# A derived tile's probabilities added into its two child tiles on VectorE

### What does this kernel compute?

```python
g_x = psp(conv1x1(x, g_w, g_b))            # 128 x 725, means over windows of 64, 16, 8 and 4 steps
phi = g_x
theta = conv1x1(x, theta_w, theta_b)       # 128 x 1600
f = einsum('bnc,bcs->bns', theta, phi)     # 1600 x 725 scores
f = softmax(f, axis=-2)                    # over the 1600 positions n
y = einsum('bns,bsc->bnc', f, g_perm)      # 1600 x 128, the second product
y = softmax(y, axis=-2)
z = conv1x1(y, W_w, W_b) + x
out = relu(batch_norm(z))
```

### Which lines change?

The derived tile no longer enters the second product. Its pooled position j has the g entry that is half the sum of the g entries of tiles 0 and 1 in row j. So its probabilities, times 0.5 and times the ratio of the child's softmax sum to its own, are added into the unscaled exponentials of tiles 0 and 1 (`merge`: two instructions of 121x800 for each half of the columns). The second product then runs over five tiles, in parts (2, 3), (4), (0, 1), and for the last image (0, 1), (2, 3), (4). The two places where VectorE adds the scores of tiles 0 and 1 become one instruction that adds, halves and takes the maximum; the maximum over 1600 columns and its halving become one over two values. The scaling of gT for the derived tile goes. TensorE's and VectorE's lists are reordered around it.

```diff
@@ -35,12 +36,14 @@
     ST = -(-S // P)
     SR = -(-S // ST)
     SP = ST * SR
-    GT = 2
-    GC = ST // GT
+    LOTS = ((0, 1), (2, 3), (4,), (5,))
+    Y_PARTS = ((2, 3), (4,), (0, 1))
+    LAST_Y_PARTS = ((0, 1), (2, 3), (4,))
+    GC = len(Y_PARTS)
     GROUPS = NC * GC
     BY_CHUNKS = (0, 3)
     BANK = 512
-    assert CW <= BANK and N == NC * CW and ST == GC * GT
+    assert CW <= BANK and N == NC * CW
...
@@ -272,15 +277,16 @@
             return GROUPS * b + (LAST_ORDER if b == LAST else IN_ORDER).index((c, GC - 1)) + 1
-        def lot_tiles(lot):
-
-            return range(GT * lot, GT * lot + GT)
-
-        def wait_probs(engine, b, lot):
-
-            engine.wait_ge(probs_ready, 2 * (MADE * b + min(lot_tiles(lot)[-1] + 1, MADE)))
-            if DERIVED in lot_tiles(lot):
-                engine.wait_ge(derived_probs_ready, 2 * (b + 1))
+        def y_part(b, q):
+            return (LAST_Y_PARTS if b == LAST else Y_PARTS)[q]
+
+        def sum_order(b):
+
+            return (0, 3, 1, 2) if b == LAST else (0, 1, 2, 3)
+
+        def sums_through(b, lot):
+
+            return len(LOTS) * b + sum_order(b).index(lot) + 1
         block = ctx.enter_context(nc.Block())
...
@@ -529,15 +535,20 @@
                 if b < LAST and c >= 2 and q == 0:
                     pe.wait_ge(y_saved, 4 * b + c - 1)
+                tiles = y_part(b, q)
                 if c == 0:
-                    wait_probs(pe, b, q)
-                    pe.wait_ge(gT_scaled_ready, GC * b + q + 1)
+                    lot = [t in tiles for t in range(ST)].index(True) // 2
+                    pe.wait_ge(gT_scaled_ready, GC * b + lot + 1)
+                if 0 in tiles and c % 2 == 0:
+
+                    pe.wait_ge(merged, 4 * b + 2 * (c // 2 + 1))
                 dst = y_chunk_ps(b, c)
-                for t in lot_tiles(q):
+                for t in tiles:
                     mm = nc.tensor.matmul(dst, gT_scaled[0:SR, t * P:(t + 1) * P], probs[0:SR, b % 2, t, chunk(c)],
-                                          start=(t == 0), stop=(t == ST - 1))
+                                          start=(q == 0 and t == tiles[0]),
+                                          stop=(q == GC - 1 and t == tiles[-1]))
                 mm.then_inc(group_used, 1)
             def y_groups(b, groups):
...
@@ -648,21 +659,21 @@
                 y_group(p - 1, 0)
                 out_part(p - 2, 3)
                 y_group(p - 1, 1)
+                y_group(p - 1, 2)
                 scores(p, 1)
-                y_group(p - 1, 2)
                 y_group(p - 1, 3)
                 y_group(p - 1, 4)
                 y_group(p - 1, 5)
+                y_group(p - 1, 6)
                 scores(p, 2)
-                y_group(p - 1, 6)
                 y_group(p - 1, 7)
                 y_group(p - 1, 8)
+                y_group(p - 1, 9)
                 scores(p, 3)
-                y_group(p - 1, 9)
                 y_group(p - 1, 10)
                 y_group(p - 1, 11)
+                next_g(p + 1)
                 scores(p, 4)
-                next_g(p + 1)
                 next_theta(p + 1, 0)
                 next_theta(p + 1, 1)
                 out_part(p - 1, 0)
...
@@ -784,7 +795,7 @@
                 act.wait_ge(derived_max_ready, b + 1)
                 for half in range(2):
                     sums = probs[0:SR, b % 2, DERIVED, chunk(2 * half, 2)]
-                    nc.scalar.activation(sums, sums, ACT.Exp, bias=neg_max[0:SR, DERIVED:DERIVED + 1], scale=0.5,
+                    nc.scalar.activation(sums, sums, ACT.Exp, bias=neg_max[0:SR, DERIVED:DERIVED + 1],
                                          accum_out=zhalf[0:SR, half, DERIVED:DERIVED + 1]
                                          ).then_inc(derived_probs_ready, 1)
...
@@ -934,8 +945,10 @@
                 def derive(half):
-                    nc.vector.tensor_tensor(derived_sums(b, half), score_units(b, 1)[half][0:SR, :, 0:CW],
-                                            derived_sums(b, half), ALU.add).then_inc(derived_ready, 1)
+                    nc.vector.tensor_tensor_reduce(
+                        derived_sums(b, half), score_units(b, 1)[half][0:SR, :, 0:CW], derived_sums(b, half),
+                        scale=0.5, scalar=LEAST, op0=ALU.add, op1=ALU.max,
+                        accum_out=derived_half_max[0:SR, half:half + 1]).then_inc(derived_ready, 1)
                 half_maximum(0)
                 if t == 1:
...
@@ -950,14 +963,8 @@
             def derived_maximum(b):
                 dve.wait_ge(derived_ready, 2 * (b + 1))
-                if b > 0:
-
-                    dve.wait_ge(derived_max_ready, b)
-                nc.vector.tensor_reduce(derived_max[0:SR, 0:1], probs[0:SR, b % 2, DERIVED, :], AX.X, ALU.max,
-                                        negate=True).then_inc(derived_max_step, 1)
-                dve.wait_ge(derived_max_step, b + 1)
-                nc.vector.tensor_scalar(neg_max[0:SR, DERIVED:DERIVED + 1], derived_max[0:SR, 0:1], 0.5, None,
-                                        ALU.mult).then_inc(derived_max_ready, 1)
+                nc.vector.tensor_reduce(neg_max[0:SR, DERIVED:DERIVED + 1], derived_half_max[0:SR, :], AX.X, ALU.max,
+                                        negate=True).then_inc(derived_max_ready, 1)
             def save_y(b, c):
...
@@ -998,24 +1005,43 @@
             def sum_halves(b, lot):
-                wait_probs(dve, b, lot)
-                span = slice(lot_tiles(lot)[0], lot_tiles(lot)[-1] + 1)
+                if lot == 3:
+                    dve.wait_ge(derived_probs_ready, 2 * (b + 1))
+                else:
+                    dve.wait_ge(probs_ready, 2 * (MADE * b + LOTS[lot][-1] + 1))
+                span = slice(LOTS[lot][0], LOTS[lot][-1] + 1)
                 nc.vector.tensor_tensor(zsum[0:SR, span], zhalf[0:SR, 0, span], zhalf[0:SR, 1, span],
                                         ALU.add).then_inc(zsum_ready, 1)
             def invert_sums(b, lot):
-                span = slice(lot_tiles(lot)[0], lot_tiles(lot)[-1] + 1)
-                dve.wait_ge(zsum_ready, GC * b + lot + 1)
+                span = slice(LOTS[lot][0], LOTS[lot][-1] + 1)
+                dve.wait_ge(zsum_ready, sums_through(b, lot))
                 nc.vector.reciprocal(zinv[0:SR, span], zsum[0:SR, span]).then_inc(zinv_ready, 1)
+            def merge_ratio(b):
+
+                dve.wait_ge(zinv_ready, sums_through(b, 3))
+                nc.vector.tensor_scalar(ratio[0:SR, :], zsum[0:SR, 0:2], zinv[0:SR, DERIVED:DERIVED + 1], 0.5,
+                                        ALU.mult, ALU.mult).then_inc(ratio_ready, 1)
+
+            def merge(b, half):
+
+                dve.wait_ge(ratio_ready, b + 1)
+                cols = chunk(2 * half, 2)
+                for t in range(2):
+                    nc.vector.scalar_tensor_tensor(
+                        out=probs[0:SR, b % 2, t, cols], in0=probs[0:SR, b % 2, DERIVED, cols],
+                        scalar=ratio[0:SR, t:t + 1], in1=probs[0:SR, b % 2, t, cols],
+                        op0=ALU.mult, op1=ALU.add).then_inc(merged, 1)
+
             def scale_gT(b, lot):
                 dve.wait_ge(gT_saved, b + 1)
-                dve.wait_ge(zinv_ready, GC * b + lot + 1)
+                dve.wait_ge(zinv_ready, sums_through(b, lot))
                 if b > 0:
                     dve.wait_ge(group_used, GROUPS * b)
-                for t in lot_tiles(lot):
+                for t in LOTS[lot]:
                     cols = slice(t * P, (t + 1) * P)
                     last = nc.vector.tensor_scalar(gT_scaled[0:SR, cols], gT[0:SR, b % 2, cols],
                                                    zinv[0:SR, t:t + 1], None, ALU.mult)
...
@@ -1147,34 +1173,49 @@
                 sum_halves(p, 2)
                 save_theta_lo(p + 1, 1)
                 invert_sums(p, 2)
+                scale_gT(p, 2)
+                sum_halves(p, 3)
                 residual(p - 1, 2)
-                scale_gT(p, 2)
+                invert_sums(p, 3)
+                merge_ratio(p)
+                merge(p, 0)
                 maxima(p + 1, 0)
+                merge(p, 1)
                 residual(p - 1, 3)
             def end_of_first():
                 save_theta_lo(1, 0)
                 save_theta_lo(1, 1)
-                maxima(1, 0)
                 sum_halves(0, 2)
                 invert_sums(0, 2)
                 scale_gT(0, 2)
+                maxima(1, 0)
+                sum_halves(0, 3)
+                invert_sums(0, 3)
+                merge_ratio(0)
+                merge(0, 0)
+                merge(0, 1)
             def closing():
                 before = LAST - 1
                 maxima(LAST, 1)
                 save_y(before, 0)
+                derived_maximum(LAST)
                 maxima(LAST, 2)
-                save_y(before, 1)
                 sum_halves(LAST, 0)
                 invert_sums(LAST, 0)
-                derived_maximum(LAST)
```

(17 more changed lines are left out.)

### Where does the old version spend its time?

One profiled execution on the slowest core, in us unless ns is written; L12 is line 12 of the kernel. 1 busy time (PEld: TensorE's weight loads), 2 busy tenths in 40 slices (PEclk: granted clock), 3 DMA queues, 4 the chain that ended last, 5 costly groups with the idle time before them and its releaser, 6 DMA issues.

```text
span 341.6 us, 3726 instructions; the slowest of 8 cores (338.3 to 341.6 us)
## 1 busy us (share of the span) xinstructions
PE 324.0 (95%) x1280; PEld 236.4 (69%) x1280; DVE 225.4 (66%) x443; ACT 182.0 (53%) x309; POOL 56.8 (17%) x84
## 2 busy tenths in 40 slices
PE   2778979999999999999999999999999999999996
PEld 0467667768767686767866696777866687677655
DVE  1479866767775876667775887567776785757430
ACT  0427752279342975269433875259534773754335
POOL 1170501015010420006010330107010310000000
PEclk9989989999999999999999999999999999999999
DMA  6970000000640024400550024400610021101304
GB/s 174 286 259 0 3 0 1 2 0 0 240 114 32 0 101 142 145 0 1 187 160 38 2 96 145 146 0 0 213 77 0 0 86 60 49 0 50 144 0 192
DMA packets 10642, 26.85 MB, mean 79 GB/s; under 512 B 1536, under 2 KB 2688, under 8 KB 10624
## 3 DMA queue, kind: packets, MB, share of 16 engines
q1 hardware_dynamic: 9504, 26.22, 22.6%
q10 hardware_dynamic: 1120, 0.40, 0.6%
HBM read 13.51 MB, written 13.11 MB: 78 GB/s over the span
## 4 chain that ended last, share of the span: by engine, by line
PE 86%; DVE 5%; DMA 4%; issue 2%; ACT 2%; ACTq 1%; DVEq 0%
PE pair_b L539 33%; PE f_ps L513 8%; PE f_ps L514 8%; PE f_ps L515 8%; PE f_ps L539 5%; PE pair_b L472 5%; PE pair_a L472 5%; DMA Ww_sb<-in_W_wT 4%; PE pair_a L453 3%; PE pair_b L561 2%; PE pair_b L563 1%; PE pair_b L562 1%; PE f_ps L462 1%; DVE half_max L932 1%; PE pair_a L561 1%
## 5 line engine op out<-in xcount | busy, mean ns | idle before, releaser
L539 PE MATMUL pair_b<-probs,gT_scaled 121*128 121x400 f32 x336 | 118.2, 499 | 0.0
L777 ACT ACTIVATE probs<-f_ps,neg_max 121x800 f32<-121x800 f32 x72 | 66.1, 924 | 95.2 <-DVE neg_max L945 95.2
L539 PEld LDWEIGHTS pair_b<-probs,gT_scaled 121*128 121x128 f32 x336 | 63.5, 190 | 39.6
L932 DVE TENSOR_REDUCE half_max<-f_ps 121x1 f32<-121x800 f32 x56 | 55.4, 990 | 37.5 <-PE f_ps L515 35.4
L513 PE MATMUL f_ps<-theta_hi,phi_hi 128*121 128x400 f32 x144 | 59.1, 410 | 2.5 <-DVE theta_lo L906 1.9
L514 PE MATMUL f_ps<-theta_lo,phi_hi 128*121 128x400 f32 x144 | 51.2, 356 | 0.0
L515 PE MATMUL f_ps<-theta_hi,phi_lo 128*121 128x400 f32 x144 | 50.9, 353 | 0.0
L513 PEld LDWEIGHTS f_ps<-theta_hi,phi_hi 128*121 128x121 f32 x144 | 27.1, 188 | 7.6 <-issue 2.1
L472 PE MATMUL pair_b<-x_ring,tw_sb 128*128 128x400 f32 x64 | 25.0, 535 | 6.8 <-DMA tw_sb<-in_theta_wT 6.8
L514 PEld LDWEIGHTS f_ps<-theta_lo,phi_hi 128*121 128x121 f32 x144 | 27.2, 189 | 4.0 <-issue 3.8
L813 ACT ACTIVATE x_ring<-x_ring,bn_c,bn_a 128x800 f32<-128x800 f32 x28 | 28.7, 1050 | 2.3 <-DVE x_ring L1029 2.3
(11 more groups left out here) (119 smaller groups left out, 468.3 us busy)
## 6 DMA issues: line engine op xcount, KB each, us to landing
x_ring<-in_x SPq DMA_DIRECT2D x32, 400.0 KB, 4.5
out<-x_ring SPq DMA_DIRECT2D x30, 400.0 KB, 2.8
out<-x_ring SPq DMA_DIRECT2D x4, 200.0 KB, 2.0
tw_sb<-in_theta_wT ACTq DMA_DIRECT2D x1, 128.0 KB, 6.0
gw_sb<-in_g_wT ACTq DMA_DIRECT2D x1, 128.0 KB, 7.8
Ww_sb<-in_W_wT ACTq DMA_DIRECT2D x1, 128.0 KB, 12.2
gb_sb<-in_g_b ACTq DMA_DIRECT2D x1, 0.5 KB, 8.6
tb_sb<-in_theta_b ACTq DMA_DIRECT2D x1, 0.5 KB, 10.5
```

The costliest lines, as they stand in the source:

```text
L539: mm = nc.tensor.matmul(dst, gT_scaled[0:SR, t * P:(t + 1) * P], probs[0:SR, b % 2, t, chunk(c)], start=(t == 0), stop=(t == ST - 1))
L777: nc.scalar.activation(probs[0:SR, b % 2, t, chunk(2 * half, 2)].rearrange("p (c n) -> p c n", c=2), score_units(b, t)[half][0:SR, :, 0:CW ...
L932: op = nc.vector.tensor_reduce(halves[:, half:half + 1], scores, AX.XY, ALU.max)
```

### How fast was the old version?

| | |
|---|---|
| time, median of 3 runs | 345.01 us (344.78 to 346.09) |
| profiled execution, its time | 343.66 us |
| span of its slowest core (of 8: 338.3 to 341.6) | 341.6 us |
| TensorE matmuls, busy | 324.0 us, 95% |
| VectorE, busy | 225.4 us, 66% |
| ScalarE, busy | 182.0 us, 53% |
| GpSimd, busy | 56.8 us, 17% |
| granted TensorE clock, cores | 0.99 to 1.0 of full speed |

### Did it help?

Run time went up by 1.0%.

The changed kernel takes 348.88 us, the median of 6 runs (347.06 to 349.18), beside 344.89 us for the kernel before (6 runs, 343.66 to 346.09). The ratio is 1.010, with a 95% interval of 1.007 to 1.013: about 4 us slower. The profiled execution took 349.18 us, with a span of 346.4 us on its slowest core. Two cores have this span: the page is of one, the other views of the other. Some executions of these kernels ran some per cent slower with a lower granted clock on some cores; the ratios, and the 328.8 us further down, leave them out.

A forecast was written before the change was run, and what follows sets the result against it. TensorE was taken to bound the kernel, with 86% of the chain of waits. Six steady batches gaining 7 us and the closing 4 made 345 less 11, 334 us; predicted 334.5 us, 8 in 10 between 328.5 and 342.

The forecast's parts named there:

- What was removed: Second product on TensorE: dropping one tile in four chunks removes 2.7 us from each of eight batches, 21.5 us at most.
- What an instruction would cost: VectorE: four merges of 121x800 per batch, 1.04 us each by the nearest form, about 4 us added.
- the way to a slower kernel that the forecast named: VectorE's derive with its maximum takes double 0.98 us; six batches lose 0.6 us each, time 347 us; slower: chance 0.10.
- The merges in a steady batch: VectorE idles 2.4 us before the maximum, so some 1.6 us of merges less 0.3 show, giving back about 1.3 of 2.7.
- I allow 0.2 more where the projection of the next image has moved: Steady batch: the next image's projection, moved ahead of the last scores, gives back 0.2 us more.
- The closing holds two products, and I give it 4 of its 5.4 us: End of the kernel: two products' saving of 5.4 us, of which 4 us was counted as gain.
- Six steady batches gain about 1.2 us each: Steady phase: six batches each keep about 1.2 us of the 2.7 us removed, 7 us together.

### Why was the prediction wrong?

The forecast was 334.5 us, faster; measured were 348.9 us, 4 us slower than before. Of the 14.4 us between forecast and result, the traces put about 7.0 us in five steady batches (1.2 us of gain forecast for each, 0.2 us of loss measured), 4.7 us in the closing and 2.5 us in the first batch.

**What was removed: right.** 21.5 us of TensorE work were reckoned, from four records in 1.35 us. 64 records fewer are in the trace, at the same duration each.

**What an instruction would cost: right.** The merges take 1.05 us each (1.04 forecast from the nearest form). The addition with its maximum takes 0.98 us, as much as the plain addition, so the way to a slower kernel that the forecast named, that it might take double, did not happen. The kernel became slower by another way.

**The merges in a steady batch: right.** About 1.3 us of lag per batch were reckoned from the idle time of VectorE in that stretch (2.4 us against 4), as a wait of the next scores for an exponential and of one chunk for a save by VectorE. These two waits are in the trace, at 0.86 and 0.53 us; with the merges cut to one column of 800 the batch was 1.06 us shorter.

**"I allow 0.2 more where the projection of the next image has moved": wrong, it cost 1.45 us or more per batch.** This is the step that failed in the steady batches. The projection to g was moved by one step, ahead of the last scores, and the move was taken as a loss of room on VectorE alone. But the projection also releases ScalarE and then GpSimd, which builds the next image's pooled features. Counted from VectorE's maxima of tile 4, GpSimd's subtraction came 1.06 us earlier than before, the second half of VectorE's subtraction for the low part of y only 0.53 us. So GpSimd started 0.11 us ahead of it, where it had been 0.42 us behind. That subtraction then took up to 2.23 us instead of 0.98, and the one for the low part of W 1.10 instead of 0.48, and TensorE's output part stood for 0.58 and 0.87 us in one batch, 0.57 and 1.11 us in another. With the projection moved back alone, both had their old durations and the kernel took 342.7 us. With the orders of the change kept and GpSimd made to wait for VectorE's subtraction, it took 344.9 us.

**"The closing holds two products, and I give it 4 of its 5.4 us": wrong, it lost 0.7 us.** VectorE's list was read for the steady phase only. In the closing the next scores waited 2.35 us for a residual (x added to an output) that stood behind two merges. The last second product waited 2.04 us for an exponential, which came late because VectorE's merges ahead of it had themselves waited 3.13 us for the derived tile's exponential. With those merges set behind what TensorE waits for, the kernel took 344.9 us.

**"Six steady batches gain about 1.2 us each": the first of the six is not steady, and it lost 1.3 us.** It has the same collision, and all four merges of the first image stand together there, so that TensorE waits for them by 1.5 to 2.2 us, once. With the merges cut to one column that batch was 1.7 us shorter. No run tried another order there, and what else makes it worse than a steady batch stays open.

**The main cause of the measured outcome** is the time that the merges take in VectorE's in-order list, ahead of results that TensorE waits for: with the merges cut to one column of 800 the kernel took 335.6 us, 13.3 us less. Of these, 5.9 us lie in the closing, 5.3 us in the five steady batches and 1.7 us in the first batch. The forecast had charged about the right size in the steady batches, but only 1.4 us in the closing. The second cause, separate from it, is the earlier place of the projection with the collision that it brought on: undoing the move gave 6.2 us, and only keeping GpSimd's subtraction behind VectorE's gave 4.0. With both out the kernel took 328.8 us, so the two hold 20.1 of the 25.5 us that were given back (21.5 saved, 4.0 lost). The other 5.4 us were not isolated. A steady batch of that run still lies 0.86 us above the bare TensorE work (37.04 against 36.18). Of this, 0.57 us is a wait of tile 4's scores for tile 3's exponential; it shows with the projection at its old place and a second product of five tiles. With the merges whole, the projection moved back and the merges at the end set later, the kernel took 338.8 us, 6 us less than before the change.

### What carries over to other kernels?

Work that is moved from a full engine to one with spare time costs nothing only where the spare time lies: compare the added time with the idle time between two instructions that the full engine waits for, in every stretch, the opening and the closing too. When an instruction changes its place, follow what it releases on all engines: here a product that was moved by one step let a third engine start 0.1 us ahead of VectorE instead of 0.4 us behind it. Where a VectorE instruction that reads two SBUF tensors and a GpSimd instruction that reads SBUF come at about the same time, try a wait on the engine that has time, and compare the durations.

### What did the runs show of the hardware?

- A VectorE subtraction of two SBUF tensors, 128x800, took 0.98 us alone and 2.23 us when a GpSimd subtraction had started 0.11 us before it; it ended 0.85 us after GpSimd's. Where VectorE was first, by 0.42 us, it kept its 0.98 us.
- Not every overlap with GpSimd did this. In the kernel before, `Ww_lo` started at 154.79 us, while three short GpSimd additions ran from 154.18 to 155.36 us, and kept its 0.48 us.
- Adding a PSUM and an SBUF operand, scaling and reducing by maximum in one VectorE instruction took 980 ns for 121x800, plus 83 ns to read the accumulator, beside 981 ns for the addition alone.
- A VectorE instruction that merges two SBUF tensors with a scalar for each partition took 1046 ns for 121x800 and 215 ns for 121x1.
